# Window attention with a convolution: products of queries and keys split three to five between two engines, and issued a step ahead

## The diff under test

`OWN` goes from 4 to 3: VectorE has positions 0 to 2, GpSimd 3 to 7, in both products. GpSimd's products of queries and keys become an item of their own, "ahead" n + 1, in step n behind av n - 1. Front n + 1 moves to the head of step n. The products of queries and keys keep two buffers (`PQ`), those of values get one of their own (`PA`); `AA` has one buffer, `Q` two. The waits follow: qk n waits for "ssum" n - 2 in place of "asum" n - 2, av n for "asum" n - 1, VectorE's last instruction of over n for GpSimd's sum of round n - 1.

```diff
@@ -1116,16 +1116,16 @@
-    OWN = 4
+    OWN = 3
...
-    Q = [k.alloc([8, 8, 16]) for _ in range(3)]
+    Q = [k.alloc([8, 8, 16]) for _ in range(2)]
     VT = [k.alloc([8, 8, 8]) for _ in range(3)]
-    PR = [k.alloc([4096]) for _ in range(2)]
-    SG, AA = [k.alloc([8 - OWN, 8, 8]) for _ in range(2)], [k.alloc([8, 8, 8]) for _ in range(2)]
+    PQ, PA = [k.alloc([4096]) for _ in range(2)], k.alloc([4096])
+    SG, AA = [k.alloc([8 - OWN, 8, 8]) for _ in range(2)], k.alloc([8, 8, 8])
...
     def order():
         yield "front", 0
+        yield "ahead", 0
         for n in range(NJ + 2):
+            if n + 1 < NJ:
+                yield "front", n + 1
             if n < NJ:
                 yield "qk", n
             if n >= 2:
                 yield "lepe", n - 2
             if 1 <= n <= NJ:
                 yield "av", n - 1
+            if n + 1 < NJ:
+                yield "ahead", n + 1
             if n < NJ:
                 yield "soft", n
-            if n + 1 < NJ:
-                yield "front", n + 1
...
@@ scalar, front
-                q, le = Q[n % 3], LE[n % 3]
+                q, le = Q[n % 2], LE[n % 3]
                 act.wait_ge(pool, "av", n - 3)
                 act.wait_ge(dve, "av", n - 3)
                 act.wait_ge(pool, "a2", n - 3)
-                if n >= 2:
-                    act.wait_ge(dve, "qk", n - 2)
+                act.wait_ge(dve, "qk", n - 2)
+                act.wait_ge(pool, "qk", n - 2)
...
-                            if w.stop <= OWN:
-                                nc.scalar.activation(qp[:, w], qkv[:, :, :, 0:8], ACT.Copy).then_inc(*act.done("q", n))
+                            if w.start < OWN:
+                                own = min(w.stop, OWN)
+                                nc.scalar.activation(qp[:, w.start:own], qkv[:, 0:own - w.start, :, 0:8], ACT.Copy).then_inc(
+                                    *act.done("q", n))
...
@@ vector
             if what == "qk":
                 dve.wait_ge(act, "l", n)
-                dve.wait_ge(dve, "asum", n - 2)
+                dve.wait_ge(dve, "ssum", n - 2)
...
             elif what == "av":
                 dve.wait_ge(act, "e", n)
+                dve.wait_ge(dve, "asum", n - 1)
...
-                dve.wait_ge(pool, "a2", n - 2)
+                dve.wait_ge(pool, "a2", n - 1)
...
@@ gpsimd
-            if what == "qk":
+            if what == "ahead":
                 pool.wait_ge(act, "l", n)
-                pool.wait_ge(dve, "asum", n - 2)
+                pool.wait_ge(dve, "ssum", n - 2)
...
             elif what == "av":
                 pool.wait_ge(act, "e", n)
-                pool.wait_ge(dve, "ssum", n)
+                pool.wait_ge(dve, "asum", n - 1)
```

More of the change, by code:

```diff
@@ L1369, in vector @@
                 dve.wait_ge(act, "l", n)
-                dve.wait_ge(dve, "asum", n - 2)
-                pv, q = PR[n % 2].rearrange("p (w i j c) -> p w i j c", w=8, i=8, j=8), Q[n % 3]
+                dve.wait_ge(dve, "ssum", n - 2)
+                pv, q = PQ[n % 2].rearrange("p (w i j c) -> p w i j c", w=8, i=8, j=8), Q[n % 2]
                 for w in range(OWN):
@@ L1380, in vector @@
                 dve.wait_ge(dve, "attn", n - 2)
-                nc.vector.tensor_reduce(SP[n % 2].rearrange("p w i j -> p (w i j)"), PR[n % 2].rearrange("p (s c) -> p s c", c=8),
+                nc.vector.tensor_reduce(SP[n % 2].rearrange("p w i j -> p (w i j)"), PQ[n % 2].rearrange("p (s c) -> p s c", c=8),
                                         AX.X, ALU.add).then_inc(*dve.done("ssum", n))
@@ L1388, in vector @@
                 dve.wait_ge(act, "e", n)
-                pv = PR[n % 2].rearrange("p (w i c j) -> p w i c j", w=8, i=8, c=8)
+                dve.wait_ge(dve, "asum", n - 1)
+                pv = PA.rearrange("p (w i c j) -> p w i c j", w=8, i=8, c=8)
                 for w in range(OWN):
@@ L1402, in vector @@
                 dve.wait_ge(dve, "attn", n - 1)
-                nc.vector.tensor_reduce(AP, PR[n % 2].rearrange("p (s c) -> p s c", c=8), AX.X, ALU.add).then_inc(*dve.done("asum", n))
+                nc.vector.tensor_reduce(AP, PA.rearrange("p (s c) -> p s c", c=8), AX.X, ALU.add).then_inc(*dve.done("asum", n))
                 dve.wait_ge(dve, "asum", n)
-                dve.wait_ge(pool, "a2", n - 2)
-                nc.vector.tensor_tensor(AA[n % 2].rearrange("p w i c -> p (w i) c"), aa, r.unsqueeze(2).to_broadcast([P, 64, 8]), ALU.mult
+                dve.wait_ge(pool, "a2", n - 1)
+                nc.vector.tensor_tensor(AA.rearrange("p w i c -> p (w i) c"), aa, r.unsqueeze(2).to_broadcast([P, 64, 8]), ALU.mult
                                         ).then_inc(*dve.done("attn", n))
@@ L1460, in gpsimd @@
                 wait_a2(pool, n)
-                le, aa, o = LE[n % 3], AA[n % 2], A2[a2(n) % 2]
+                le, aa, o = LE[n % 3], AA, A2[a2(n) % 2]
                 if n < 8:
```

## What the kernel has to compute

```python
q, k, v = split(tok @ qkv_w)                       # 16 channels each
def _branch(q, k, v, cw, cb, ...):                 # windows of 8 tokens, 8 channels, 1 head
    lepe = depthwise_conv3x3(v_window, cw) + cb
    attn = softmax(part(q) * 8 ** -0.5 @ part(k).T)   # 8 x 8 in each window
    return attn @ v_window + lepe
att = concatenate([x1, x2], axis=-1) @ proj_w + proj_b
tok = tok + layernorm16(att) * ln_w + ln_b
```

## The kernel as it stood

| | |
|---|---|
| time, median of 3 runs | 5221.11 us (5209.8 to 5226.85) |
| the profiled execution | 5222.23 us, span 5221.0 us |
| the step loop of the layer | 1614.6 to 1898.1 us |
| granted TensorE clock, mean of the span | 0.927 |
| share of the span that VectorE is busy | 58% |
| share of the span that GpSimd is busy | 32% |

### Its profile

How to read it: one execution, slowest core, us unless ns; L and a number is a source line. 1 busy time by engine, 2 the same in 40 slices (tenths; PEclk the granted TensorE clock), 3 DMA queues, 4 the chain that set the end, 5 groups by cost and what they waited for, 6 DMA issues and landing times. The chain is left out here.

```text
span 5221.0 us, 65766 instructions
## 1 busy us (share of the span) xinstructions
PE 4487.0 (86%) x23000; PEld 2381.0 (46%) x23000; DVE 3036.8 (58%) x5498; ACT 1674.0 (32%) x3306; POOL 1651.4 (32%) x1828
## 2 busy tenths in 40 slices
PE   6996888899998667887999888749999997997688
PEld 5773222244445443554333333325555554443466
DVE  5875777668777987884455565643333333565432
ACT  1112666622112325663222222201111111454332
POOL 1324222000114653552011113455555554112411
PEclk9997999999997678999999999969999998998699
DMA  4330000110000002000011110029999987001000
GB/s 144 92 93 10 2 2 2 44 45 1 0 1 1 0 10 112 1 1 29 29 30 56 30 49 21 22 75 222 238 236 233 218 194 178 10 1 45 2 15 19
DMA packets 154390, 327.67 MB, mean 63 GB/s; under 512 B 25841, under 2 KB 39665, under 8 KB 152498
## 3 DMA queue, kind: packets, MB, share of 16 engines
q1 hardware_dynamic: 107090, 222.90, 13.2%
q0 software_dynamic: 46976, 100.56, 9.9%
HBM read 377.91 MB, written 79.30 MB: 88 GB/s over the span
## 5 line engine op out<-in xcount | busy, mean ns | idle before, releaser
L205 PE MATMUL ps<-arena 128*128 128x512 f32 (+17 forms) x18744 | 3935.3, 451 | 450.3 <-ACT arena L1294 52.3
L205 PEld LDWEIGHTS ps<-arena 128*128 128x128 f32 (+6 forms) x18744 | 1855.3, 164 | 2331.4 <-issue 1210.6
L210 PE MATMUL ps<-arena 128*128 128x128 f32 (+2 forms) x3232 | 423.8, 271 | 245.5 <-DVE arena L266 51.3
L210 PEld LDWEIGHTS ps<-arena 128*128 128x128 f32 (+2 forms) x3232 | 346.5, 140 | 421.0 <-issue 195.1
L2871 POOL DMA_INDIRECT moe_y<-arena x191 | 304.7, 1595 | 303.2 <-DVE arena L2840 235.3
L256 POOL TENSOR_SCALAR arena<-arena 128x1 f32<-128x1 f32 x160 | 54.5, 340 | 982.5 <-DVE arena L250 980.6
L867 DVE TENSOR_REDUCE arena<-ps 128x2 f32<-128x1024 f32 x256 | 303.8, 1218 | 86.3 <-PE ps L205 85.6
L2400 ACT ACTIVATE arena<-ps 128x1024 f32<-128x1024 f32 (+3 forms) x256 | 166.2, 701 | 577.2 <-PE ps L205 569.2
L2426 DVE TENSOR_REDUCE arena<-ps 128x2 f32<-128x256 f32 (+3 forms) x256 | 199.0, 819 | 257.5 <-PE ps L205 257.5
L2823 DVE SCALAR_TENSOR_TENSOR arena<-ps,arena 128x128 f32<-128x128 f32 x382 | 103.6, 313 | 409.3 <-ACT arena L2810 343.9
L841 ACT ACTIVATE arena<-ps 128x512 f32<-128x512 f32 x512 | 277.7, 597 | 129.3 <-PE ps L205 126.7
(11 more groups left out here) (310 smaller groups left out, 3924.2 us busy)
## 6 DMA issues: line engine op xcount, KB each, us to landing
arena<-in_L_ffn_gu SPq DMA_DIRECT2D x191, 768.0 KB
arena<-in_L_ffn_dn SPq DMA_DIRECT2D x191, 256.0 KB
arena<-in_L_ffn_dn SPq DMA_DIRECT2D x191, 128.0 KB
arena<-in_L_ffn_w SPq DMA_DIRECT2D x64, 256.0 KB
moe_y<-arena SPq DMA_DIRECT2D x34, 256.0 KB
arena<-in_L_ffn_w_gate SPq DMA_DIRECT2D x32, 256.0 KB
arena<-in_L_ffn_w_up SPq DMA_DIRECT2D x32, 256.0 KB
arena<-in_L_ffn_w_down SPq DMA_DIRECT2D x32, 256.0 KB
```

What stands on the lines that cost most here:

```text
L205: return self.nc.tensor.matmul(out, lhsT, rhs, start=start, stop=stop, skip_group_check=True)
L210: return self.nc.tensor.transpose(out, in_, ident[0:n, 0:n])
```

## Measured

The kernel needs nearly the same time, 0.37% less.

The changed kernel took 5202.09 us (median of 11 runs, 5198.35 to 5205.82), the kernel before 5221.23 (11 runs, 5209.8 to 5228.6): a ratio of 0.9963, interval 0.9955 to 0.9971, so 15 to 23.5 us faster. The forecast of 5196 was 6 us too low; 5202 lies inside the stated range of 5182 to 5210. The profiled execution took 5202.09 (span 5200.8), 20.1 less than that of before.

A forecast was written before the change was run, and what follows sets the result against it. VectorE, which hardly waits, sets the step; in the first half a loop through GpSimd and ScalarE does. Gains of 5.2 + 16.4 + 4.8 - 1.2 = 25.2 us give 5197.0 profiled, 5196 median, range 5182 to 5210.

The forecast's parts named there:

- Start: Start of the step loop: the 6.40 us wait goes, GpSimd's first products become five, 5.2 us gained.
- Eleven steps: Steps from 1631.90 to 1819.54: 187.64 us become 11 x 15.565 = 171.2, 16.4 us gained.
- Four steps: Four more steps of the loop, each 1.20 us shorter by two fewer VectorE products: 4.8 us gained.
- End: Ahead of the last large sum: one more GpSimd value product, 1.2 us lost.
- The value products: GpSimd's five value products end near 7.4 us in a step, 3.1 us before VectorE's second large sum at 10.5.
- the copies: ScalarE's projection copies, now ahead of the exponential, end at about 6.8 us, covered by 2.7 before it is wanted.
- TensorE waited: First-half steps at the 0.50 clock: TensorE needs 15.15 to 15.4 of 15.57 us, a margin of 0.2 to 0.4.
- TensorE's second, third and fourth tile: Within a step: second tile from about 11 to 14.6 us, third to 18.1, fourth to 6.1 of the next step.
- The stage ends in a barrier, so it all shows: End of the changed stage: the whole 25.2 us gain reaches the total, 5222.2 profiled giving 5197.0.
- TensorE in the first half: Rival: tiles keep their 2.13 us wait, six steps stay at 17.27; 15.0 us gained, 5206; chance 0.08.
- a start that doesn't move: Rival: front 1's last tile waits at the slow clock; without the 5.2, 20.0 us gained, 5201; chance 0.06.
- the two engines hold each other off: Rival: GpSimd's products stand still while VectorE reads; 5217, or 5295 if during the large sums; chance 0.04.

The follow-up runs named there:

- e7: Changed kernel with VectorE's query-key products reading the queries from SBUF in place of PSUM, so both operands are in SBUF: 5236.92 us (one run).
- e8: Changed kernel with TensorE's small bias matmul done twice in each half tile of the first half: 5231.15 us (one run).
- e1: The changed kernel again, nothing altered, for a second profile: 5194.54 us (one run).
- e3: Kernel before with OWN = 3 alone, its order and buffers kept: 5255.24 us, ratio 1.0062.
- e12: e10 with six more unused matmuls ahead of TensorE's last transposes, before the layer's second loop: 5186.04 us, ratio 0.9932.
- e9: Changed kernel with one unused VectorE sum of 832 numbers behind the layer's last instruction, TensorE waiting for it: 5200.69 us, ratio 0.9965.
- e2: The kernel before again, nothing altered, for a second profile: 5217.33 us (one run).
- e4: Changed kernel with OWN back at 4, so the new order alone: 5209.59 us, ratio 0.9979.
- e10: e5 with VectorE taking five positions in round 0's query-key products and round 15's value products: 5185.16 us, ratio 0.9929.
- e5: Changed kernel with ten unused matmuls where TensorE idles ahead of the next layer: 5188.36 us, ratio 0.9945.

## Afterwards

### Why the prediction came out as it did

- *The terms of the sum.* Start: from the first product to the second step 17.26 us became 12.00, 5.3 gained (forecast 5.2). Eleven steps: 187.64 became 1829.27 - 2 x 15.57 - 1626.90 = 171.23, 16.4 gained (16.4). Four steps: 4.8 (4.8). End: 12.09 became 13.29, 1.2 lost (1.2). Together 25.24 (25.2).
- *The covers.* The value products were 3.0 us early (3.1 forecast), the copies 2.53 (2.7), GpSimd idled 2.1 a step (2), TensorE waited 0.26 (0.2 to 0.4). TensorE's second, third and fourth tile of a front ran from 10.9 to 21.7 us after a step's first product, as counted.
- *The step that failed: "The stage ends in a barrier, so it all shows".* Of 25.2 us, 0.5 went in the rest of the layer, and the next layer took 7.6 more, since the clock at its start stayed at 0.50. `l2_attn` gave 3.6 back. What is left, 20.7, is the difference of the two profiles but for the 0.6 of the other layers; the medians differ by 19.1. The barrier keeps the order of the work, not the speed of what stands behind it. The forecast took the time of everything behind the barrier to be the same, and no term of the sum stood for it.
- *The rivals.* TensorE in the first half and a start that doesn't move did not happen, by the steps themselves. 5202 lies near the 5201 of the second, but for another reason, which only the start's rows tell apart: it moved by 5.3. That the two engines hold each other off is real with two SBUF operands (e7) and absent here. That TensorE has little room at the slow clock is shown by e8, where steps grew to 18.50 us.

What stays open. Over thirteen profiles the length of `l1_xattn` goes with its time at 0.50, from 80.49 us (4.2 at 0.50) to 93.47 (35.4). For `l2_attn` that holds at the ends alone, from 1000.27 (71.7) to 1006.86 (88.7): the two profiles of before, with 78.5 and 85.3 us at 0.50, differ by 0.12 us in length. So the gain in `l2_attn` is measured in both pairs of profiles (3.6 and 3.4 us), but its cause is not shown. Nor does it simply follow the late rise: after, e1, e7 and e8 have both, but e3 has a late rise and a longer `l2_attn` (1002.83), and e12 no late rise and the shortest (1000.27). It is also not shown which part of the border makes the rise late. In after the clock fell 5.1 us ahead of the border and in before 6.0; e9 shows that 0.9 us of delay is enough to turn one into the other, but not why. In the nine profiles without added products the two go together: a fall 6.0 to 6.3 us ahead of the border and a rise 4.0 to 4.3 behind it (before, e2, e4, e9), or a fall 4.8 to 5.4 ahead and a rise 22 to 32.5 behind (after, e1, e3, e7, e8).

### What to carry to other kernels

Read the step from the engine that never waits, take its instructions from start to start, and check each other engine's cover within that step; here that gave the loop's 25 us gain to a few tenths. Then read the clock at the end of the stage: if the engine of the next stage idles there, the next stage can give back part of the gain, here 7.6 of 25 us, so a sum that ends at the stage's barrier needs a bound for it on both sides. Moving work to another engine and moving it earlier belong together: one alone cost 34 us, the other gained 11, both 19.

### What the runs showed of the hardware

- The granted clock stayed at 0.50 during 44 matmuls without a gap (19.25 us) and for 32.5 us in all; in e10 for 31 us of gapless matmuls and transposes, in e8 for 61 us of gapless matmuls. Being busy did not bring it back at once.
- 1 us of work put in front of a border (e9) took 9 us off the next 44 matmuls, and ten unused products (e5) did the same. e9's total stayed near the changed kernel's, e5's fell.
- VectorE's product of 512 numbers took 0.68 us with one operand in PSUM. With both in SBUF it took 0.68 where it started ahead of GpSimd and 1.75 beside GpSimd's products, which went from 1.26 to 1.71.
